# Last stage: gate chunks of three pairs ahead of their up chunks, down weights turned later, fewer passes to round the gate

**Trace summary.** The page is one execution under the profiler, slowest core; times in us unless marked ns, Lnnn a source line. Parts: engine busy times, 40 slices in busy tenths (PEclk is TensorE's granted clock), DMA queues, the critical chain, the costliest instruction groups (busy, mean ns, idle before and its releaser), DMA issues. The chain is left out here.

```text
span 879.0 us, 13319 instructions
## 1 busy us (share of the span) xinstructions
PE 770.0 (88%) x4007; PEld 581.8 (66%) x4008; DVE 600.3 (68%) x1193; ACT 323.0 (37%) x502; POOL 180.8 (21%) x186
## 2 busy tenths in 40 slices
PE   3887787889899999999988999999999499987297
PEld 1444343457676767767665878877777399977275
DVE  8999999873457668494656442467998765638764
ACT  0999889431213212122166545320000232136510
POOL 0243434213323313230210110002444000310000
PEclk9999999999999999999967999999999799999599
DMA  1455554452300000000220014030000010000033
GB/s 39 87 85 103 114 104 73 63 147 86 116 1 0 0 0 0 0 1 0 66 82 0 1 32 183 1 144 1 0 0 0 1 56 18 0 1 1 0 116 118
DMA packets 24167, 40.40 MB, mean 46 GB/s; under 512 B 7532, under 2 KB 14281, under 8 KB 24127
## 3 DMA queue, kind: packets, MB, share of 16 engines
q1 hardware_dynamic: 19105, 26.17, 8.8%
q0 software_dynamic: 3072, 8.39, 7.3%
q10 hardware_dynamic: 1950, 5.33, 1.9%
HBM read 23.18 MB, written 8.33 MB: 36 GB/s over the span
## 5 line engine op out<-in xcount | busy, mean ns | idle before, releaser
L846 PE MATMUL B<-right,left 125*128 (+2 forms) x417 | 91.5, 358 | 19.8 <-DVE right L517 13.1
L393 POOL DMA_DIRECT2D totals<-block_out x64 | 56.6, 1031 | 115.5 <-DMA totals<-block_out 63.5
L846 PEld LDWEIGHTS B<-right,left 125*128 (+1 forms) x417 | 37.7, 100 | 57.1 <-issue 27.7
L517 DVE TENSOR_SCALAR right<-iota_h,record 125x1250 f16 (+1 forms) x139 | 75.3, 542 | 0.0
L2087 PE MATMUL H<-qT_high,guT_high 128*128 128x250 f32 (+1 forms) x240 | 69.5, 289 | 1.6 <-DVE qT_low L1757 1.6
L2087 PE MATMUL H<-qT_low,guT_high 128*128 128x250 f32 (+1 forms) x240 | 68.0, 283 | 0.0
L2087 PE MATMUL H<-qT_high,guT_low 128*128 128x250 f32 (+1 forms) x240 | 67.9, 283 | 0.0
L610 DVE TENSOR_TENSOR X<-Y,X 125x512 f32 (+1 forms) x20 | 13.8, 691 | 77.0 <-PE Y L939 75.9
L939 PE MATMUL Y<-WT_high,xT_high 128*125 128x512 f32 x160 | 65.9, 412 | 0.0
L939 PE MATMUL Y<-WT_low,xT_high 128*125 128x512 f32 x160 | 63.0, 394 | 0.0
L939 PE MATMUL Y<-WT_high,xT_low 128*125 128x512 f32 x160 | 62.9, 393 | 0.0
(11 more groups left out here) (285 smaller groups left out, 1870.7 us busy)
## 6 DMA issues: line engine op xcount, KB each, us to landing
totals<-block_out POOLq DMA_DIRECT2D x64, 128.0 KB, 4.1
out<-X SPq DMA_DIRECT2D x20, 250.0 KB
w1raw<-in_L_gnn_W SPq DMA_DIRECT2D x4, 1024.0 KB, 8.9
ct_dram<-ct_stage ACTq DMA_DIRECT2D x10, 312.5 KB
X<-in_x SPq DMA_DIRECT2D x6, 500.0 KB
X<-in_x ACTq DMA_DIRECT2D x4, 500.0 KB
CT<-ct_dram SPq DMA_DIRECT2D x2, 937.5 KB
GU<-in_L_ffn_w_gate SPq DMA_DIRECT2D x1, 1536.0 KB, 6.4
```

The source lines that it names most:

```text
L393: pool.dma_start(totals[lanes, par], block_out[32 * part - 32:32 * part, q], accum_op=ALU.add).then_inc(added_up[par][q], 16)
L517: return dve.tensor_scalar(right[odd][:, slot, :].rearrange("p a d -> p (a d)"), iota_h[0:P, 0:N], record[:, bass.ds(t, 1), 1:2].rearrange ...
L846: ins = pe.matmul(out[:, at:at + size], lhs, right[odd][:, slot, at:at + size].rearrange("p a d -> p (a d)"), start=start, stop=stop)
```

**Old kernel.**

| | before |
|---|---|
| time, median of 3 | 881.49 us (872.87 to 882.04) |
| profiled execution, its own time | 880.81 us |
| its span | 879.0 us |
| TensorE matmul busy | 770.0 us (88%) |
| TensorE weight load busy | 581.8 us (66%) |
| VectorE busy | 600.3 us (68%) |
| ScalarE busy | 323.0 us (37%) |
| GpSimd busy | 180.8 us (21%) |
| granted TensorE clock, mean | 0.953 |

**Computes.**

```python
def act_qdq(x):
    qmax = 2.0 ** (ACT_BITS - 1) - 1.0
    scale = jnp.maximum(jnp.max(jnp.abs(x)) / qmax, 1e-12)
    return jnp.clip(jnp.round(x / scale), -qmax - 1.0, qmax) * scale
def fixed_qdq_u16(x):
    scale = 1.0 / 65536.0
    return jnp.clip(jnp.round(x / scale), 0.0, 65535.0) * scale
...
x = act_qdq(x)                                    # 1250 x 1024
up = act_qdq(x @ lpbq_dequant(w_up).T)            # 1250 x 384
gate = act_qdq(x @ lpbq_dequant(w_gate).T)
sig = fixed_qdq_u16(jax.nn.sigmoid(gate))
gate = act_qdq(gate * sig)
o = act_qdq(gate * up)
return o @ lpbq_dequant(w_down).T
```

**Change tried.** Pairs 2, 3 and 4 (before: 3 and 4) make their gate chunks first and their up chunks after. The turned features have three slots in place of two. Gate, up and down weights have tiles of their own, and the turned down weights take the place of the gate weights, so they are turned among the up chunks. The rounding of the sigmoid loses one ScalarE pass and its VectorE passes are put in another form: instead of scaling by 65536 and adding and taking off a large number, 192 is added to the sigmoid itself and taken off in the multiplication with the gate. The gate's second integers are made on VectorE (before: ScalarE), ahead of the up part's maximum, and the up part's subtraction is part of the multiplication. The diff, cut:

```diff
...
+UNIT_MAGIC = 192.0
...
+        gateT = [at(n, [128, KD, QI], W1L_AT + HALF * w) for w, n in enumerate(("gateT_high", "gateT_low"))]
+        upT = [at(n, [128, KD, QI], W1L_AT + HALF * (2 + w)) for w, n in enumerate(("upT_high", "upT_low"))]
+        wdT = [at(n, [128, QC, D], W1L_AT + HALF * w) for w, n in enumerate(("wdT_high", "wdT_low"))]
...
+        qT = [at("qT_high", [128, 3, KD, PAIR], W1L_AT + 4 * HALF), at("qT_low", [128, 3, KD, PAIR], 2 * HALF - SLOT)]
...
-        FIRST = PAIRS - 2
-
-        UNITS = [
-            (FIRST, 0, 2), (FIRST, 2, 1), (LAST, 0, 2), (LAST, 2, 1),
-            (FIRST, 3, 2), (FIRST, 5, 1), (LAST, 3, 2), (LAST, 5, 1)]
+        FIRST = 2
+
+        APART = range(FIRST, PAIRS)
+        UNITS = [(g, first, n) for a in range(2) for g in APART for first, n in ((QC * a, 2), (QC * a + 2, 1))]
+        GATES = len(UNITS) // 2
...
+        def place(g):
+
+            return 2 - g % 3
...
             quant.round(dve, step, wd_blocks, 0)
-            measure(2)
-            low_pair(4, (0, 1))
-            low_weights(range(W_FILLS, W_FILLS + 2))
-            low_pair(4, (2, 3))
-            low_weights(range(W_FILLS + 2, W_FILLS + D_FILLS))
-            for u in range(4):
+            measure_unit(0)
+            measure_unit(1)
+            low_pair(4)
+            for u in range(2, GATES):
                 measure_unit(u)
-            dve.wait_ge(measured, FIRST + 4)
+            dve.wait_ge(measured, FIRST + GATES)
             dve.tensor_reduce(big[:, 1:2], big2[:, 0, :], AX.X, ALU.max).then_inc(found, 1)
             scales(dve, step, 1, 1)
...
-            def sigmoid_integers(c):
-                dve.wait_ge(s_raised, c + 1)
-                dve.tensor_scalar(S[:, c % 2], S[:, c % 2], -MAGIC, None, ALU.add).then_inc(s_scaled, 1)
-
             def gate(c):
 
-                if c < QC - 1:
-                    dve.wait_ge(s_scaled, c + 1)
-                else:
-                    dve.wait_ge(s_last, 1)
-                dve.scalar_tensor_tensor(G[:, c], S[:, c % 2], 65535.0, G[:, c], ALU.min, ALU.mult).then_inc(gated, 1)
+
+                dve.wait_ge(sigmoid_done, c + 1)
+                dve.tensor_scalar(S[:, c % 2], S[:, c % 2], 65535.0 / 65536.0, UNIT_MAGIC, ALU.min, ALU.add
+                                  ).then_inc(s_ready, 1)
+                dve.wait_ge(s_ready, c + 1)
+                dve.scalar_tensor_tensor(G[:, c], S[:, c % 2], -UNIT_MAGIC, G[:, c], ALU.add, ALU.mult).then_inc(gated, 1)
                 dve.wait_ge(gated, c + 1)
                 dve.tensor_reduce(big3[:, 0, c:c + 1], G[:, c], AX.X, ALU.max, apply_absolute_value=True
                                   ).then_inc(measured, 1)
+
+            def low_down(first, last):
+                low_weights(range(W_FILLS + first, W_FILLS + last))
...
             gate_integers(2)
-            sigmoid_integers(0)
             gate(0)
-            sigmoid_integers(1)
+            low_down(0, 2)
+            measure_unit(GATES)
             gate(1)
-            measure_unit(4)
+            low_down(2, 4)
+            measure_unit(GATES + 1)
             gate(2)
-            dve.wait_ge(measured, FIRST + 4 + QC + 1)
+            dve.wait_ge(measured, FIRST + GATES + 2 + QC)
             step(dve.tensor_reduce(big[:, 6:7], big3[:, 0], AX.X, ALU.max))
-
-            dve.tensor_scalar(big[:, 3:4], big[:, 6:7], sc[:, 1:2], 1.0 / 65536.0, ALU.mult, ALU.mult).then_inc(found, 1)
-
-            def up_steps(c):
-                step(dve.tensor_scalar(U[:, c], U[:, c], sc[:, 10:11], MAGIC, ALU.mult, ALU.add))
-
-            def up_integers(c):
-                if c > 0:
-                    dve.wait_ge(u_scaled, c)
-                dve.tensor_scalar(U[:, c], U[:, c], -MAGIC, 32767.0, ALU.add, ALU.min).then_inc(u_ready, 1)
-
-            for u in range(5, 8):
-                measure_unit(u)
+            dve.tensor_tensor(big[:, 3:4], big[:, 6:7], sc[:, 1:2], ALU.mult).then_inc(found, 1)
+            low_down(4, 6)
+            measure_unit(GATES + 2)
+            measure_unit(GATES + 3)
             scales(dve, step, 2, 3)
-
-            dve.tensor_scalar(sc[:, 7:8], sc[:, 1:2], sc[:, 11:12], 1.0 / 65536.0, ALU.mult, ALU.mult
-                              ).then_inc(coef_ready, 1)
-            dve.wait_ge(measured, FIRST + 8 + QC)
+            dve.tensor_tensor(sc[:, 7:8], sc[:, 1:2], sc[:, 11:12], ALU.mult).then_inc(coef_ready, 1)
+            low_down(6, 8)
+            for c in range(QC):
+                dve.wait_ge(g2_magic, c + 1)
+                dve.tensor_scalar(G[:, c], G[:, c], -MAGIC, 32767.0, ALU.add, ALU.min).then_inc(g2_ready, 1)
+            measure_unit(GATES + 4)
+            measure_unit(GATES + 5)
+            dve.wait_ge(measured, FIRST + 2 * GATES + QC)
             dve.tensor_reduce(big[:, 2:3], big2[:, 1, :], AX.X, ALU.max).then_inc(found, 1)
             scales(dve, step, 3, 2)
             dve.tensor_tensor(sc[:, 5:6], sc[:, 3:4], sc[:, 2:3], ALU.mult).then_inc(coef_ready, 1)
-            up_steps(0)
-            up_integers(0)
+            step(dve.tensor_scalar(U[:, 0], U[:, 0], sc[:, 10:11], MAGIC, ALU.mult, ALU.add))
+            dve.wait_ge(g2_ready, QC)
+
+
             for c in range(QC):
-                dve.wait_ge(g2_scaled, c + 1)
-                dve.wait_ge(u_ready, c + 1)
-                step(dve.scalar_tensor_tensor(G[:, c], G[:, c], 32767.0, U[:, c], ALU.min, ALU.mult))
-                if c + 1 < QC:
-                    up_integers(c + 1)
+                if c > 0:
+                    dve.wait_ge(u_scaled, c)
+                step(dve.scalar_tensor_tensor(G[:, c], U[:, c], -MAGIC, G[:, c], ALU.add, ALU.mult))
...
-            evacuate(LAST, (0, 1))
-            down_high(0, 2)
+            evacuate(3, (2, 3))
             unit_out(1)
-            evacuate(LAST, (2, 3))
-            down_high(2, 6)
+            evacuate(4, (0, 1))
             unit_out(2)
-            down_high(6, 8)
-            unit_out(3)
-            act.wait_ge(magic_set, 2)
+            evacuate(4, (2, 3))
+            for u in range(3, GATES):
+                unit_out(u)
+            act.wait_ge(magic_set, 1)
             act.wait_ge(coef_ready, 2)
...
-                act.wait_ge(sigmoid_done, c + 1)
-                in_steps(S[:, c % 2], S[:, c % 2], 65536.0).then_inc(s_raised, 1)
-
+
+            unit_out(GATES)
             sigmoid(0)
-            unit_out(4)
             sigmoid(1)
-            unit_out(5)
+            down_high(0, 2)
+            unit_out(GATES + 1)
             sigmoid(2)
-            act.wait_ge(s_raised, QC)
-            act.activation(S[:, 0], S[:, 0], ACT.Identity, bias=magic[:, 1:2]).then_inc(s_last, 1)
-            unit_out(6)
-            unit_out(7)
+            down_high(2, 4)
+            unit_out(GATES + 2)
+            down_high(4, 6)
+            unit_out(GATES + 3)
             act.wait_ge(coef_ready, 3)
             in_steps(G[:, 0], G[:, 0], sc[:, 7:8]).then_inc(g2_magic, 1)
-            act.wait_ge(g2_magic, 1)
-            act.activation(G[:, 0], G[:, 0], ACT.Identity, bias=magic[:, 1:2]).then_inc(g2_scaled, 1)
+            down_high(6, 8)
             in_steps(G[:, 1], G[:, 1], sc[:, 7:8]).then_inc(g2_magic, 1)
+            unit_out(GATES + 4)
+            in_steps(G[:, 2], G[:, 2], sc[:, 7:8]).then_inc(g2_magic, 1)
+            unit_out(GATES + 5)
             act.wait_ge(coef_ready, 4)
-            in_steps(U[:, 1], U[:, 1], sc[:, 10:11]).then_inc(u_scaled, 1)
-            act.wait_ge(g2_magic, 2)
-            act.activation(G[:, 1], G[:, 1], ACT.Identity, bias=magic[:, 1:2]).then_inc(g2_scaled, 1)
-            in_steps(U[:, 2], U[:, 2], sc[:, 10:11]).then_inc(u_scaled, 1)
-            in_steps(G[:, 2], G[:, 2], sc[:, 7:8]).then_inc(g2_magic, 1)
-            act.wait_ge(g2_magic, 3)
-            act.activation(G[:, 2], G[:, 2], ACT.Identity, bias=magic[:, 1:2]).then_inc(g2_scaled, 1)
+            for c in range(1, QC):
+                in_steps(U[:, c], U[:, c], sc[:, 10:11]).then_inc(u_scaled, 1)
             act.wait_ge(coef_ready, 5)
...
-            with pe.Fori(1, FIRST) as g:
-                products(g, g % 2)
+            products(1)
...
-            def next_down(m):
-                down(range(W_FILLS + 2 * m + 2, W_FILLS + 2 * m + 4))
-
-
-            pe.wait_ge(tq_done, Q_FILLS * FIRST + Q_FILLS + 2)
-            unit(0)
-            turn(LAST, (0, 1))
+            def turned_pair(g):
+                pe.wait_ge(tq_done, Q_FILLS * g + Q_FILLS + 2)
+
+            turned_pair(2)
+            unit(0, lambda m: turn(3, (0, 1)) if m == 1 else None)
+            turn(3, (2, 3))
+            unit(1)
+            turned_pair(3)
+            unit(2, lambda m: turn(4, (0, 1)) if m == 1 else None)
+            turn(4, (2, 3))
+            unit(3)
+            turned_pair(4)
+            unit(4)
+            unit(5)
             pe.wait_ge(quant.ready, 1)
-            down(range(W_FILLS, W_FILLS + 2))
-            unit(1)
-            turn(LAST, (2, 3))
```

(134 more changed lines are left out.)

**Outcome.** New time over old: 0.9942, so faster.

The kernel after takes 875.14 us (median of 20 runs, 871.99 to 878.32), the kernel before 881.25 us (20 runs, 872.87 to 886.55). The ratio is 0.9942, 95% interval 0.9926 to 0.9958, so about 5 us faster, 0.6%.

The account below looks back on a forecast made before the run. TensorE was taken to bound the last stage's first part, VectorE and ScalarE passes its tail. About 3 us from the first and 2.4 from the tail, together 5.5: 881.5 - 5.5 = 876 us, range 868 to 881.5.

Parts of the forecast that it names:

- Both halves of the gain: Last stage: the last product before the down products ends about 3 us sooner, and the tail behind it shrinks by 2.4 us.
- TensorE stands still twice, 5.7 us in all: First part of the last stage: TensorE idles in 3.60 us for down weights and 2.30 us for the last pair's low part.
- The wait for the down weights goes: First part: down weights now follow the gate chunks, so TensorE's first wait, in a stretch of 3.60 us, disappears.
- About 2 us of new waits, as pairs are needed sooner, and 1 us among the up chunks: First part: pairs 3 and 4 needed 8.6 and 17 us sooner, weights' rounding ahead in VectorE's queue; new waits 2 and 1 us.
- Nine up chunks cover the gate's passes; one pass per chunk is gone; a tail of 19 us, 2.4 less: Behind the last product: nine up chunks, some 26 us, hide the gate's passes, one rounding pass per chunk goes; 21.4 becomes 19 us.
- ScalarE would be late by about 2 us for the last output: Tail: ScalarE and VectorE still at the last gate chunk when the last up output arrives, about 2 us late.
- The way to the other side: VectorE's queue falls behind, TensorE waits at every down-weight bank and the spread, 885 us; slower by over 1% got 0.08.

**Why the prediction was right, and where its steps were off.**

It gave 876 us (868 to 881.5), about 5.5 us less; measured are 875.1 us and a ratio of 0.9942, about 5 us. In the traces the stage of the change, from a fixed point in it to the first product with the down weights, is 6.1 us shorter. Both halves of the gain were named, but that the first half came out so near is in part luck.

**The main cause.** Two separate gains. In the old kernel TensorE waits 4.2 us among the gate chunks, 2.6 us for the dequantised down weights and 1.6 us for the last pair's low part, and behind the first of these waits its granted clock is at 0.50. In the new kernel it waits 2.3 us ahead of its last up product and the clock stays at 1.00: that product ends 2.8 us sooner. And the tail, from that product to the first down product, which VectorE and ScalarE fill, falls from 21.9 to 18.6 us, because the up part's three subtractions (0.81 us each) are gone from it and the gate's integers are ready before the up part's scale is. With only the subtractions put back into the new kernel the tail is 21.0 us and the kernel takes 877.4 us; the part ahead of the tail stays at 65.12 us.

**TensorE stands still twice, 5.7 us in all.** This was misread. The rows it was read from count the gate and up products alone; in the same two stretches TensorE turns the last pair's features for 1.0 and 0.7 us, work that stays. It waited 4.2 us. Left out, on the other side, was the clock behind the first wait: in the old kernel with that wait moved, the same 534 matmuls take 62.1 us of busy time in place of 63.7, 1.6 us less. The two errors nearly offset each other. The 2.8 us by which the last product ends sooner are 1.9 us less idle and 0.9 us less busy time, where the prediction had 5.7 us of waits less 3 us of new ones.

**The wait for the down weights goes.** It did. Turning the first two down weights behind the second group of gate chunks in the old kernel, with the copies that follow them and nothing else, shortens the part ahead of the tail by 4.86 us, leaves the tail at 21.90 us and brings the kernel to 876.6 us. In the trace that is four fifths of the stage's 6.1 us; by the ratios, 0.9961 beside 0.9942, it is two thirds of the gain, and their intervals overlap.

**About 2 us of new waits, as pairs are needed sooner, and 1 us among the up chunks.** Measured 1.9 and 0.4 us. The reason given holds a slip: by the order of the chunks the last pair comes three chunks, 8.6 us, sooner, like the pair ahead of it, and not 17. The other cause named was the right one: with the rounding of the weights put behind the last pair's low part, the 1.9 us become 0.2 and the stage is 2.0 us shorter (871.9 us). TensorE's wait came out at the end about one for one.

**Nine up chunks cover the gate's passes; one pass per chunk is gone; a tail of 19 us, 2.4 less.** This term was undersized: from the moment the last output could be out (0.5 us behind the last product) the tail is 18.1 us, 3.3 less. The prediction put the cover first and the pass second. The runs show that neither is worth much alone: the subtraction folded into the multiplication in the old kernel, without the cover, gives 0.5 us of tail and no measurable time (881.5 us), since VectorE then waits for ScalarE; the new kernel with the subtractions put back, so with the cover and without the fold, has a tail only 0.9 us shorter than the old one. The estimate that ScalarE would be late by about 2 us for the last output was near: 1.4 us.

**The price of the third pair.** The new kernel makes the gate chunks first for three pairs. With two, as in the old one, and all else new, the kernel takes 878.1 us: the part ahead of the tail is 3.3 us shorter (61.8 us for 65.1; 1.0 of it are two fills of down weights that then stand in the tail), but the tail is 7.4 us longer, 26.0 us, longer than in the old kernel, since passes moved ahead of the up part's scale are then in the open. The prediction had no figure for the old order with the weights turned later, and so did not see that most of what it forecast was to be had from one moved wait.

**The way to the other side**, VectorE falling behind among the up chunks so that TensorE waits at every bank of down weights: it waited once, 0.4 us. The margin was thin: with the sigmoid rounded in the old passes it is 1.4 us and the stage 1.5 us longer, though the time, 876.3 us, cannot be told apart.

On 1250 columns of fp32 the subtraction (a `tensor_scalar`) takes 0.81 us, the multiplication (a `scalar_tensor_tensor`, a constant and two tensors) 1.46 and the maximum (a `tensor_reduce`) 1.46 us. The Trainium skill, "VectorE: DVE Perf Modes", section "The perf-mode tier table", has `tensor_scalar` on fp32 in SBUF at twice the rate of `tensor_tensor` and of `tensor_reduce`. The trace nearly agrees for the subtraction and the maximum, a factor of 1.8. The multiplication takes 1.46 us whether it limits the gate, as before, or takes off a constant, as after, so the fold itself costs nothing.

What stays open: why the kernel with the weights rounded later is 3.3 us faster than the new kernel by the medians where its trace shows 2.0; with 7 runs the interval holds both. And whether the third pair and the new passes are worth more in time than the one moved wait: the traces of the stage have 83.7 us for the new kernel and 84.9 for the old one with that wait moved, the times do not part them.

**What to carry to other kernels.**

Before reordering a stage, look for the one wait that ends last in it and ask whether the waiting instruction can simply stand later in its engine's queue: here that alone gave 4.9 of 6.1 us in the trace. Take the wait's length from the engine's waits and not from the busy time of one line, which here made 4.2 us into 5.7; and look at the granted clock behind it, which here cost another 1.6 us. A pass that is folded into another is worth its time only where the engine is not waiting for someone else; see first who delivers its other operand. And work moved ahead of a point where a whole-tensor maximum must be known needs something to hide behind, or it lengthens the tail (26.0 us with two pairs, 18.6 with three).

**What the runs showed of the hardware.**

The same order of work reaches the same point of the program between 735.4 and 742.4 us in eight traces, a scatter larger than the effect under study; the stage itself repeats closely (the first part 65.12 us in both kernels that share it, the tail 21.90 in both that share it).

TensorE's granted clock fell to 0.50 behind the 2.6 us wait in both kernels that have it, the old one and the old one with only the subtraction folded in, and the mean over the first part is 0.97 in both. In the six others, whose longest wait there is 0.4 to 1.8 us, it is 1.00. The first part with that wait, in the old kernel with the subtraction folded in (columns: stretch, length, TensorE busy, weight loads, VectorE, ScalarE, GpSimd, clock, DMA share, GB/s):

```profile
740.56:808.50 67.94, 63.73 (x534) 63.05 (x533) 45.79 (x57) 25.01 (x36) 10.76 (x2) 0.97 0.00 0
```

And the shorter tail, in which TensorE has only the spreads of scales to do (1.27 us of busy time in 21.90 us before, 0.80 in 18.58 after), does not spare the clock: in the first 4.0 us of down products the granted clock is 0.50 before, the lower level of 1.2 GHz, and 0.52 in 3.5 us after, with a product at 0.63 us against 0.40 later on.

```profile
829.60:833.60 4.00, 3.96 (x9) 3.12 (x10) 0.90 (x2) 1.27 (x2) 0.00 (x0) 0.50 0.00 0
```

```profile
824.70:828.20 3.50, 3.50 (x9) 2.77 (x10) 0.76 (x2) 1.13 (x2) 0.00 (x0) 0.52 0.00 0
```
